# Fewer waits on TensorE, and the layer-norm turn moved behind the q chunk in odd units of a transformer block

**Profile.** How to read it: one execution, slowest core, us unless ns; L and a number is a source line. 1 busy time by engine, 2 the same in 40 slices (tenths; PEclk the granted TensorE clock), 3 DMA queues, 4 the chain that set the end, 5 groups by cost and what they waited for, 6 DMA issues and landing times.

```text
span 159.2 us, 5102 instructions
## 1 busy us (share of the span) xinstructions
PE 147.6 (93%) x1941; PEld 116.6 (73%) x1941; DVE 98.0 (62%) x288; ACT 91.3 (57%) x213; POOL 82.7 (52%) x236
## 2 busy tenths in 40 slices
PE   7987899999979999999999998898999999999992
PEld 2665665888758778777777776675789788889882
DVE  6598996888777758778878778732524325321003
ACT  3177948587769477458448546558634623642340
POOL 7117732806856970951962953673475774662110
PEclk9999999999999999999999999999999999999998
DMA  3891620109230147100100100000001011101111
GB/s 74 240 266 40 187 88 4 26 25 244 69 82 7 27 121 178 29 5 0 32 0 4 30 0 4 2 4 0 4 0 37 7 32 43 37 0 37 41 37 37
DMA packets 11833, 8.37 MB, mean 53 GB/s; under 512 B 1097, under 2 KB 11138, under 8 KB 11810
## 3 DMA queue, kind: packets, MB, share of 16 engines
q1 hardware_dynamic: 11810, 8.05, 18.7%
HBM read 6.23 MB, written 1.20 MB: 47 GB/s over the span
## 4 chain that ended last, share of the span: by engine, by line
PE 71%; POOL 9%; DVE 9%; ACT 5%; issue 3%; POOLq 0%; ACTq 0%; DVEq 0%
PE upper L1177 12%; PE upper L884 8%; PE lower L875 7%; PE lower L935 6%; PE upper L865 5%; PE upper L856 5%; PE upper L935 5%; PE upper L825 3%; PE lower L912 2%; PE upper L891 2%; DVE nm L696 2%; PE lower L901 2%; POOL km L364 2%; PE lower L936 2%; PE lower L848 1%
## 5 line engine op out<-in xcount | busy, mean ns | idle before, releaser
L491 ACT ACTIVATE ex<-lower 128x1024 f32<-128x1024 f32 x32 | 31.0, 1021 | 24.1 <-PE lower L875 24.1
L696 DVE TENSOR_REDUCE nm<-upper 128x4 f32<-128x512 f32 x32 | 20.6, 685 | 8.8 <-PE upper L868 8.8
L1177 PE MATMUL upper<-w,hg 128*128 128x144 f32 (+2 forms) x160 | 21.3, 286 | 0.4 <-ACT hg L592 0.4
L1177 PEld LDWEIGHTS upper<-w,hg 128*128 128x128 f32 (+2 forms) x160 | 20.2, 189 | 1.2 <-ACT hg L592 0.6
L592 ACT ACTIVATE hg<-lower 128x256 f32<-128x256 f32 (+1 forms) x23 | 8.8, 384 | 20.0 <-PE lower L936 19.8
L702 DVE TENSOR_REDUCE nm<-upper 128x8 f32<-128x1024 f32 x16 | 19.4, 1215 | 0.0
L884 PE MATMUL upper<-ex,vp 128*32 128x128 f32 x512 | 17.3, 275 | 0.3 <-DVE nm L696 0.3
L364 POOL TENSOR_TENSOR km<-kt,few 128x768 f32<-128x768 f32 x6 | 8.8, 1471 | 16.4 <-ACT kt L513 16.4
L865 PE MATMUL upper<-km,qt 32*128 32x384 f32 x128 | 14.8, 531 | 1.3 <-issue 1.0
L884 PEld LDWEIGHTS upper<-ex,vp 128*32 128x32 f32 x512 | 13.1, 109 | 2.5 <-issue 0.8
L480 ACT ACTIVATE ht<-lower,mod 128x128 f32<-128x128 f32 x32 | 12.9, 454 | 3.4 <-PE lower L851 2.8
(11 more groups left out here) (159 smaller groups left out, 333.5 us busy)
## 6 DMA issues: line engine op xcount, KB each, us to landing
gates<-gate_d SPq DMA_DIRECT2D x1, 1152.0 KB, 8.0
out_x<-yo SPq DMA_DIRECT2D x7, 144.0 KB, 1.9
gates<-gate_d SPq DMA_DIRECT2D x1, 864.0 KB, 6.2
xs<-in_x SPq DMA_DIRECT2D x4, 144.0 KB, 2.9
xs<-in_x SPq DMA_DIRECT2D x2, 288.0 KB, 5.7
bl<-left_d SPq DMA_DIRECT2D x1, 512.0 KB, 4.8
qt<-kt SPq DMA_DIRECT2D x6, 64.0 KB
k<-kt SPq DMA_DIRECT2D x24, 9.0 KB
```

The source lines that it names most:

```text
L491: nc.scalar.activation(ex[:, b % 2, 2 * i:2 * i + 2, :], lower[:, 2 * i:2 * i + 2, :], ACT.Exp, scale=SCALE).then_inc(ex_ready, 1)
L696: nc.vector.tensor_reduce(nm[:, r, TILE * j + MROW:TILE * j + MROW + 4], bank(4 + j).rearrange("p (h m) -> p h m", h=4), AX.X, ALU.max, ne ...
L1177: mm = nc.tensor.matmul(bank(6 + b)[:, 0:D], hg[0:n, g % 2, c, b * N:(b + 1) * N], w2[0:n, c, :], start=(c == 0), stop=(c == NCH - 1))
```

**Timings so far.**

| | before |
|---|---|
| time, median of 3 | 161.97 us (161.70 to 162.13) |
| time of the profiled execution | 161.24 us |
| its span | 159.2 us |
| PE busy | 147.6 us (93%) |
| DVE busy | 98.0 us (62%) |
| ACT busy | 91.3 us (57%) |
| POOL busy | 82.7 us (52%) |
| chain that ended last | PE 71%, POOL 9%, DVE 9%, ACT 5%, issue 3% |

**Task.**

```python
ada = silu(t_emb) @ w_ada + b_ada
shift_a, scale_a, gate_a, shift_f, scale_f, gate_f = split(ada, 6)
x = x + gate_a * attn(modulate(ln(x), shift_a, scale_a), w_qkv, b_qkv, w_proj, b_proj)
h = modulate(ln(x), shift_f, scale_f)
h = gelu(h @ w_fc1 + b_fc1) @ w_fc2 + b_fc2
return x + gate_f * h
# modulate(x, shift, scale) = x * (1 + scale) + shift, per batch
# attn: softmax(q k^T / 3) v per head, then the projection
```

**Patch.** On TensorE, waits in the unit loop are dropped or limited to the units that are left to need them. In odd units the turn and the turned-back attention now stand straight behind the q chunk, ahead of the projection, the turned maxima and the turned result. The turned left-over rows go to bank 1, beside the main rows, where they went to bank 2. ScalarE copies them to `hl` right after `modulate`, and ahead of its copies of the turned-back attention; VectorE's copy is gone.

```diff
@@ ScalarE, unit loop
+                G = turn_group(u)
+                if G is not None:
+                    modulate(G, bank(1))
+                    left_copy(G)
                 if is_batch(u - 1):
                     attended_copy(u - 1)
-                G = turn_group(u)
-                if G is not None:
-
-                    modulate(G, bank(1))
@@ VectorE, unit loop
-                if turn_group(u) is not None:
-
-                    left_copy(turn_group(u), bank(2)[0:LROWS, GT:GT + GT // 2])
@@ TensorE, unit loop
                 if is_batch(u + 2):
                     b = u + 2
-                    if u < 2:
-                        pe.wait_ge(km1_ready, 1)
-                    else:
-                        pe.wait_ge(km_ready, b // GB - 1)
-                    pe.wait_ge(both_copied, b // GB)
-                    if b // GB == 1:
-                        pe.wait_ge(fourth_keys, 2)
-                    else:
-                        pe.wait_ge(fourth_in, 5 * 16 * (b // GB - 1))
-                    pe.wait_ge(q_copied, b // GB)
-                    pe.wait_ge(max_ready, 3 * b)
-                    if k_group(u - 1) is not None:
-                        pe.wait_ge(k_copied, k_group(u - 1) - 1)
+                    if b % GB == 0:
+                        pe.wait_ge(q_copied, b // GB)
+                        if b // GB == 1:
+                            pe.wait_ge(km1_ready, 1)
+                            pe.wait_ge(both_copied, 1)
+                            pe.wait_ge(fourth_keys, 2)
+                        else:
+                            pe.wait_ge(km_ready, b // GB - 1)
+                            pe.wait_ge(fourth_in, 5 * 16 * (b // GB - 1))
+                    elif k_group(u - 1) is not None:
                         pe.wait_ge(both_copied, k_group(u - 1))
-                    if is_batch(u - 1):
+                    if q_group(u - 1) is None and k_group(u - 1) is None and is_batch(u - 1):
                         pe.wait_ge(ot_copied, u)
-                    if is_batch(u - 3):
-                        pe.wait_ge(pr_ready, u - 2)
...
                     b = u + 1
-                    pe.wait_ge(qa_ready, b + 1)
-                    pe.wait_ge(ex_ready, 2 * b)
+                    if u >= B - 2:
+                        pe.wait_ge(qa_ready, b + 1)
+                    if u < 2:
+                        pe.wait_ge(ex_ready, 2 * b)
                     pe.wait_ge(v_copied, b)
...
-                    if is_batch(u - 1):
-                        pe.wait_ge(at_ready, u)
                     scores_k(b)
                 if is_batch(u):
...
-                    pe.wait_ge(ex_ready, 2 * (u + 1))
-                    pe.wait_ge(v_copied, u + 1)
+                    if u == B - 1:
+                        pe.wait_ge(ex_ready, 2 * (u + 1))
+                        pe.wait_ge(v_copied, u + 1)
                     after_maxima(u, 1)
                     values(u)
                 if k_group(u) is not None:
                     g = k_group(u)
-                    pe.wait_ge(ht_ready, GB * (g + 1))
-                    pe.wait_ge(hl_ready, g)
+                    if u == 0:
+                        pe.wait_ge(ht_ready, GB * (g + 1))
+                        pe.wait_ge(hl_ready, g)
                     after_maxima(u, 2)
-                    pe.wait_ge(q_copied, g - 1)
...
                     after_maxima(u, 2)
-                    pe.wait_ge(k_copied, g - 1)
-                    pe.wait_ge(both_copied, g)
                     chunk(g, C_Q, bank(5)[:, 0:GT], q_done)
...
-                    pe.wait_ge(att_copied, 2 * (u - 1))
+                    if u > B - 2:
+                        pe.wait_ge(att_copied, 2 * (u - 1))
+                        pe.wait_ge(pr_ready, u - 2)
+
+                def turned_back():
+                    pe.wait_ge(alt_ready, 2 * u)
+                    after_exponents(u, 1)
+                    if u > B - 2:
+                        pe.wait_ge(att_copied, 2 * (u - 1))
+                    turn_back(u - 1)
+
+                if turn_group(u) is not None:
+
+                    after_exponents(u, 1)
+                    turn(turn_group(u), bank(1)[:, 0:GT], bank(1)[0:LROWS, GT:GT + GT // 2].bitcast(BF16))
+                    if is_batch(u - 1):
+                        turned_back()
+                if is_batch(u - 2):
                     after_maxima(u, 3)
-                    if u >= 3:
-                        pe.wait_ge(pr_ready, u - 2)
                     project(u - 2)
                 if is_batch(u + 2):
-                    pe.wait_ge(max_ready, 3 * (u + 3))
+                    after_maxima(u, 3)
                     turn_maxima(u + 2)
                 if is_batch(u) and u < B - 1:
                     pe.wait_ge(ot_copied, u + 1)
-                    after_exponents(u, 2)
                     turn_result(u, bank(3))
-                if is_batch(u - 1):
-                    pe.wait_ge(at_ready, u)
-                    pe.wait_ge(alt_ready, 2 * u)
-                    after_exponents(u, 1)
-                    if u >= 2:
-                        pe.wait_ge(att_copied, 2 * (u - 1))
-                    turn_back(u - 1)
-                if turn_group(u) is not None:
-                    G = turn_group(u)
-                    after_exponents(u, 1)
-                    pe.wait_ge(hl_ready, G - 1)
-                    after_exponents(u, 2)
-                    turn(G, bank(1)[:, 0:GT], bank(2)[0:LROWS, GT:GT + GT // 2].bitcast(BF16))
+                if turn_group(u) is None and is_batch(u - 1):
+                    turned_back()
                 if is_batch(u + 1):
-                    after_exponents(u, 2)
                     value_rows(u + 1)
```

More of the change, by code:

```diff
@@ L574, in _ @@
                     act.wait_ge(mod_ready, 6)
-                if is_batch(u - 1):
-                    attended_copy(u - 1)
                 G = turn_group(u)
@@ L580, in _ @@
                     modulate(G, bank(1))
+                    left_copy(G)
+                if is_batch(u - 1):
+                    attended_copy(u - 1)
                 if u < 4:
```

**Effect.** New time over old: 1.0237, so slower.

The changed kernel took 165.47 us (median of six runs, 164.46 to 166.50) against 161.66 us: ratio 1.0237, 95% interval 1.0184 to 1.0291. It is 3.8 us slower; 163.2 us was forecast. Three of its runs showed a mean granted clock of TensorE of 1.00 and took 164.46, 164.84 and 164.89 us; three showed 0.99 and took 166.06, 166.39 and 166.50 us.

A forecast was written before the change was run, and what follows sets the result against it. TensorE was taken to set the pace in units 5 to 12, a GpSimd chain close behind. About 3.7 us lost less 2.4 us gained made it about 1.3 us slower: 163.2 us, range 160.2 to 165.2.

The forecast's parts named there:

- units 3, 5, 9 and 11 lose 0.8 to 1.0 us each: TensorE, odd units: about 1.05 us of matmul work comes after the wait for GpSimd's split; 0.8 to 1.0 us lost each.
- units 1, 7 and 13 lose nothing: TensorE's turn in these units: the split of the left-over rows is there in time, so no loss.
- the dropped waits give 2.4 us back: TensorE, ahead of chunks and score products: half the idle goes, 0.15 us in each of 16 units, about 2.4 us.
- The strongest way to the other side: TensorE: hidden time stepping through some ten waits per unit, 0.4 us over 16 units, 6.4 us; 159.3 us; faster 0.30.
- the moved copies are off the path: VectorE loses 0.28 us copies and ScalarE gains them, both claimed off the path.
- 3.7 for the order: TensorE's turn put ahead of four pieces: four units' losses summed, about 3.7 us.

**Why the prediction had the direction right and the size wrong.**

**Main cause.** The change moves the turn of the normalised rows ahead of four pieces of TensorE work, but GpSimd's split of the left-over rows, which the turn needs, ends no earlier: in unit 9 it ended 5.2 us behind the start of the unit's score products before and 5.4 us after. TensorE's matmuls wait for it 6.4 us in all from 22 to 110 us, where 0.8 us were noted before, and the four pieces, which used to run during the split, run after it. With the split of the left-over rows and that of the attended rows alone moved forward on GpSimd, the changed kernel took 158.24 us instead of 165.47; the same move gave the kernel before only 1.4 us (161.57 to 160.12).

**That units 3, 5, 9 and 11 lose 0.8 to 1.0 us each: right in three of the four.** From the end of the split to the next score products it was 0.66 to 0.70 us before and 1.72 to 1.73 us after in units 5, 9 and 11: 1.03 to 1.07 us more, where the prediction took 1.05 us as the work pushed behind the wait. Call a pair the time from the first score products of an even unit to those of the next even one. Pairs 8/9 and 10/11 grew by 1.00 and 1.01 us. Pair 2/3 grew by 1.95 us, of which the clock (below) has about 1.0: the stretch behind the wait took 2.65 us there and 1.67 us in unit 9. Unit 5 is the miss: pair 4/5 grew by 0.6 us only (11.43 to 12.04), about 0.4 of it at half clock. Most of its loss was made up ahead of the split, where GpSimd's mask of the keys, late before (52.80 us, behind other work of its own), now waited for the keys alone.

**That units 1, 7 and 13 lose nothing: right in the sum, not in the mechanism.** Pair 6/7 grew by 0.08 us. But with the waits alone dropped it had shrunk by 0.48 us (11.59 to 11.11); in the changed kernel unit 7 waits 0.46 us for the split, which takes this back. Unit 13 waits 0.25 us.

TensorE does issue its matmuls in program order: in unit 9 the turned-back attention began at 84.44 us, right behind the turn, though the last of its operands had been split by 82.38. The Trainium skill says the same in "TensorE: Matmul & The Clock Gate", section "The mechanism": matmuls start and end strictly first in, first out. This trace agrees with it.

**That the dropped waits give 2.4 us back: this is the term that was mis-sized.** Dropped alone from the kernel before they gave 0.5 us (ratio 0.9958, 0.9930 to 0.9987). The 2.4 us were taken as 0.15 us in each of 16 units, half of two gaps of about 0.20 us; half of these would be 0.20 us, and neither figure is borne out. Two things were wrong. The 0.20 us gap ahead of a chunk was read as the price of the waits; it is 0.20 us still with one wait instead of three. Only the gap ahead of the score products that open an odd unit shrank, from 0.41 to 0.18 us. And a saving on TensorE was counted in full, as if TensorE set the length of every pair. In pairs 8/9 and 10/11 the chain from the key copy over GpSimd to the split sets it: with the waits alone dropped they stayed at 11.56 and 11.61 us, and the wait for the split grew from 0.8 to 1.8 us. The strongest way to the other side, 6.4 us hidden in stepping through waits, is refuted by the same run, and with the split early, where no wait for it hides a saving, putting the waits back cost 0.6 us (158.24 to 158.81).

**That the moved copies are off the path: right for the changed kernel.** TensorE's list of waits doesn't name them there. With the turn put back to the end of the odd units, ScalarE's copies do hold the next scores up, and the kernel took 163.82 us.

**What was left out: the clock.** In unit 3 TensorE stood idle for 2.24 us and then ran at a granted clock of 0.50 (1.2 GHz) until between 50 and 51 us. The three runs with a mean clock of 0.99 have a median 1.55 us above that of the three at 1.00 (166.39 and 164.84 us); the stretches at half clock in units 3 and 4 of the profiled run account for about 1.4 us by an estimate (2.65 us against 1.67 in unit 9, and in unit 4 1.11 us against 0.72 for the first group of score products). The profiled run is one of the former; that the others kept full clock through the same wait is read from their mean clock alone. In the changed kernel with the split early, every run was at 0.999 to 1.0. The Trainium skill has the rule in "TensorE: Matmul & The Clock Gate", section "What's actually happening": "the default state is throttled, and activity releases the throttle"; the trace agrees, with 0.50 behind the idle stretch and 1.00 again under load in the stretch from 51 us.

**The sum.** With 0.5 us for the waits in place of 2.4, the forecast would have been about 165.2 us, the upper end of its range. At full clock the changed kernel took 164.84 us, 3.2 us more than 161.66. That this is 3.7 for the order less 0.5 for the waits is in part luck, as unit 5 lost less than forecast and unit 7 gave back what it had saved. The clock adds 1.55 us to half of the runs, which puts the median at 165.47, 0.3 us above the range. A part of all these differences is no effect of the change: the twelve warm-up matmuls at the start, the same in every kernel, took 4.57 us in the profiled run before and 5.20 us in the one after.

What stays open: with the split early, the changed kernel beats the kernel before by 1.9 us (158.24 and 160.12). In the profiled runs, from unit 0 on, about 0.8 us of this goes with the dropped waits and 0.8 us with the new order and the copies on ScalarE together; these two were not tried apart, and each figure rests on one trace of each kernel.

**What to carry to other kernels.**

Before a consumer is moved forward in an in-order engine, read when its last input is ready, and move the producer too: here the same change cost 3.8 us with the late split (161.66 to 165.47), and gained 1.9 us where both kernels had the early one (160.12 to 158.24). Work that fills a wait is hidden; put behind the wait, it showed at its full length here (about 1.05 us a unit). Savings on an engine count where no other engine's chain closes the loop: the same dropped waits shortened pair 6/7 by 0.48 us and pairs 8/9 and 10/11 by under 0.1. Look at the length of a period, not at the gap.

**What the runs showed of the hardware that was not expected.**

One idle stretch of 2.24 us on TensorE was followed by a granted clock of 0.50 in one profiled run, while idle stretches of 1.46 and 1.48 us (units 9 and 11) were not; with the waits put back, 2.1 us of idle in unit 3 was followed by 0.50 until between 53 and 54 us. The lower mean clock showed in half of the runs of one and the same kernel, 1.55 us apart. The number of waits ahead of a chunk, three or one, left its gap at 0.20 us. The twelve warm-up matmuls at the start, the same in all eight kernels, took from 4.21 to 5.30 us.
